# Triangular inverse of a DeltaNet chunk: substitution in the two 16x16 diagonal blocks only, the block below them by two TensorE products

**Profile.** The page is one execution under the profiler, slowest core; times in us unless marked ns, Lnnn a source line. Parts: engine busy times, 40 slices in busy tenths (PEclk is TensorE's granted clock), DMA queues, the critical chain, the costliest instruction groups (busy, mean ns, idle before and its releaser), DMA issues. The chain is left out here.

```text
span 1975.9 us, 33011 instructions
## 1 busy us (share of the span) xinstructions
PE 1083.5 (55%) x12003; PEld 815.9 (41%) x12003; DVE 1319.8 (67%) x3525; ACT 605.1 (31%) x1222; POOL 801.7 (41%) x679
## 2 busy tenths in 40 slices
PE   2324554564455322229999937666422219999940
PEld 1113433343344322228877714333322217887730
DVE  3599898889885544427777749889544426887742
ACT  1323222231211000026777612112000006776620
POOL 2223323403311377735666620000067763666540
PEclk8556655665655555559999966566555559999975
DMA  4420000000000011156766421100011136676637
GB/s 116 136 98 14 2 2 2 2 2 2 2 3 3 12 51 50 50 193 228 256 232 239 172 71 35 43 21 0 0 48 48 48 120 251 238 249 230 222 98 187
DMA packets 105892, 186.69 MB, mean 94 GB/s; under 512 B 18241, under 2 KB 72195, under 8 KB 95747
## 3 DMA queue, kind: packets, MB, share of 16 engines
q1 hardware_dynamic: 86496, 148.57, 22.8%
q0 software_dynamic: 18176, 35.72, 5.3%
q10 hardware_dynamic: 1058, 0.29, 0.1%
HBM read 131.17 MB, written 56.98 MB: 95 GB/s over the span
## 5 line engine op out<-in xcount | busy, mean ns | idle before, releaser
L536 POOL DMA_INDIRECT res<-orow,idt x312 | 335.0, 1074 | 237.9 <-DVE orow L899 146.7
L525 POOL DMA_INDIRECT xs<-ysc,slot_u x256 | 248.1, 969 | 79.8 <-issue 79.8
L892 DVE TENSOR_TENSOR hidl<-hidf,hidh 128x512 fp32r<-128x512 f32 x312 | 212.7, 694 | 53.3 <-ACT hidh L1174 42.0
L1172 ACT ACTIVATE hidf<-ps,wb 128x512 f32<-128x512 f32 x312 | 212.2, 710 | 38.0 <-PE ps L1439 18.9
L1399 PE MATMUL ps<-ident,ysc 128*128 128x128 f32 x128 | 35.2, 438 | 190.1 <-DVE ysc L781 190.1
L1437 PE MATMUL ps<-yTh,wb 128*128 128x512 f32 x312 | 132.8, 426 | 7.7 <-ACT hidh L1174 5.6
L476 POOL TENSOR_TENSOR rn<-ss,neg_half 128x64 f32<-128x64 f32 x8 | 87.7, 10957 | 106.5 <-DVE ss L613 106.5
L1449 PE MATMUL ps<-hidh,wb 128*128 128x512 f32 x312 | 129.8, 416 | 0.0
L1439 PE MATMUL ps<-yTh,wb 128*128 128x512 f32 x312 | 125.1, 401 | 0.0
L1438 PE MATMUL ps<-yTl,wb 128*128 128x512 f32 x312 | 124.9, 400 | 0.0
L1451 PE MATMUL ps<-hidh,wb 128*128 128x512 f32 x312 | 123.2, 395 | 0.0
(11 more groups left out here) (225 smaller groups left out, 2882.9 us busy)
## 6 DMA issues: line engine op xcount, KB each, us to landing
wb<-wblob SPq DMA_DIRECT2D x78, 1032.0 KB
xt<-xs SPq DMA_DIRECT2D x78, 288.0 KB
wblob<-hl SPq DMA_DIRECT2D x16, 512.0 KB, 2.9
hidf<-res SPq DMA_DIRECT2D x16, 512.0 KB, 4.8
ysc<-res SPq DMA_DIRECT2D x16, 512.0 KB, 5.3
res<-orow,idt POOLq DMA_INDIRECT x312
xs<-filler SPq DMA_DIRECT2D x17, 288.0 KB, 3.6
x<-in_hidden SPq DMA_DIRECT2D x64, 64.0 KB, 2.0
```

The source lines that it names most:

```text
L525: pool.indirect_dma_start(xs[:, :], bass.IndirectOffsetOnAxis(slot_u[:, g % 2, k, n:n + 1], 0), ysc[:, g % 2, n, :], None).then_inc(sm(f"s ...
L536: pool.indirect_dma_start(res[m][:, :], bass.IndirectOffsetOnAxis(idt[:, t % IR, j:j + 1], 0), orow[:, t % 2, j, :], None, bounds_check=2 ...
L892: ve.tensor_tensor(hidl[:, t % 2, c, :], hidf[:, c, :], hidh[:, t % 2, c, :].bitcast(F32), ALU.subtract)\
L1172: ins = act.activation(hidf[:, c, :], ps[:, c, :], ACT.Gelu_apprx_tanh, bias=b_col)
```

**Old kernel.**

| what | value |
|---|---|
| median of 3 runs | 1981.42 us (1969.51 to 1984.27) |
| the profiled execution, its own time | 1977.65 us |
| its span in the trace | 1975.9 us |
| VectorE (DVE) busy over the span | 1319.8 us, 67% |
| TensorE matmul (PE) busy over the span | 1083.5 us, 55% |
| ScalarE (ACT) busy over the span | 605.1 us, 31% |
| GpSimd (POOL) busy over the span | 801.7 us, 41% |
| mean granted TensorE clock | 0.677 of full speed |

**Task.**

```python
def step(S, xs):
    qc, kc, vc, bc = xs
    kb = kc * bc[:, None]
    A = jnp.tril(kb @ kc.T, -1)
    U = solve_triangular(eye + A, vc * bc[:, None] - kb @ S, lower=True)
    o = qc @ S + jnp.tril(qc @ kc.T) @ U
    return (S + kc.T @ U, o)
...
x = x + _L0_attn_a_ref(_layernorm(x, axis=-1), ...)
x = x + _L0_ffn_ref(_layernorm(x, axis=-1), ...)
x = x + _L0_attn_b_ref(_layernorm(x, axis=-1), ...)
x = x + _L0_ffn_ref(_layernorm(x, axis=-1), ...)
```

**Modification.** Rows 16 to 31 of the substitution are no longer done on VectorE. After row 15, t_p holds the inverses X and Y of the two diagonal blocks, and zeros below. The block below them is Y N X, with N the negated lower block. VectorE transposes t_p into t_c in slot 17 (it was slot 32) and its left 16 columns, turned the other way round, into a new tile x_n in slot 18. TensorE computes one 32x32 by 32x16 product for each of the 128 systems (slot 19), ScalarE copies the result out of PSUM, TensorE computes a second product for each system (slot 21), and VectorE adds it to t_c. The four applications of t_c move to slots 22, 24, 26 and 28 of one iteration, and the transposes of wk to slots 26, 27, 28 and 30. The waits follow the new order.

```diff
@@ -183,7 +183,8 @@
         n_p = sb1("n_p", [C, C])
         t_p = sb1("t_p", [C, C])
         prod = sb1("prod", [2, SUB, SUB])
-        prod2 = sb1("prod2", [SUB, C])
+        x_n = sb1("x_n", [BPB, HEADS, C])
+        nx = sb1("nx", [BPB, HEADS, SUB])
         t_c = sb1("t_c", [BPB, HEADS, C])
 
         u = sb1("u", [2, BPB, HEADS * DV])
@@ -297,9 +298,9 @@
 
         L_VAR, L_RSTD, L_Y, L_T, L_CONV = 1, 2, 4, 9, 32
         A_PROJ, A_NORM, A_KN, A_R, A_KQT, A_GRAM = 0, 8, 20, 22, 26, 33
-        B_INV, B_TC = 1, 32
+        B_INV, B_TC, B_NX, B_MERGE = 1, 17, 19, 21
         C_STEP = 10
-        UW = ((34, 37), (9, 13))
+        UW, WT = (22, 24, 26, 28), (26, 27, 28, 30)
         POST = (17, 1)
         SLOTS = 42
@@ -652,26 +653,18 @@
 
                     ve.wait_ge(s("d_gp"), (g + 1) * CG)
                     ve.transpose(n_p[:, :, :], n_c[:, :, :, :].rearrange("p n h j -> p j (n h)")).then_inc(s("d_np"), 1)
-                if 1 <= i < C and step == 0:
+                if 1 <= i < SUB and step == 0:
                     if i == 1:
                         ve.wait_ge(s("d_np"), g + 1)
                     else:
                         ch.wait(marks["row"])
-                    if i < SUB:
-                        ins = ve.tensor_tensor(prod[:, :, 0:i, 0:i], diagonal_blocks(t_p, i, "lm -> ml"),
-                                               bc(diagonal_blocks(n_p, i, "row"), 2, i), ALU.mult)
-                    else:
-                        t_ml = t_p[:, 0:i, 0:SUB].rearrange("p l m -> p m l")
-                        n_row = n_p[:, 0:i, i:i + 1].rearrange("p l a -> p a l").to_broadcast([P, SUB, i])
-                        ins = ve.tensor_tensor(prod2[:, :, 0:i], t_ml, n_row, ALU.mult)
+                    ins = ve.tensor_tensor(prod[:, :, 0:i, 0:i], diagonal_blocks(t_p, i, "lm -> ml"),
+                                           bc(diagonal_blocks(n_p, i, "row"), 2, i), ALU.mult)
                     marks["prod"] = ch.mark(ins)
-                if 1 <= i < C and step == 1:
+                if 1 <= i < SUB and step == 1:
                     ch.wait(marks["prod"])
-                    if i < SUB:
-                        ins = ve.tensor_reduce(diagonal_blocks(t_p, i, "row out"), prod[:, :, 0:i, 0:i], AXX, ALU.add)
-                    else:
-                        ins = ve.tensor_reduce(t_p[:, i, 0:SUB], prod2[:, :, 0:i], AXX, ALU.add)
-                    marks["row"] = ch.mark(ins)
+                    marks["row"] = ch.mark(ve.tensor_reduce(diagonal_blocks(t_p, i, "row out"), prod[:, :, 0:i, 0:i],
+                                                            AXX, ALU.add))
 
             def stage_b(g, t):
                 if t == B_TC:
@@ -679,6 +672,14 @@
                     if g >= 1:
                         ve.wait_ge(s("d_uwp"), g * CG)
                     ve.transpose(t_c[:, :, :, :].rearrange("p n h i -> p i (n h)"), t_p[:, :, :]).then_inc(s("d_inv"), 1)
+                if t == B_TC + 1:
+                    ve.transpose(x_n[:, :, :, 0:SUB].rearrange("p n h x -> p x (n h)"),
+                                 t_p[:, :, 0:SUB].rearrange("p i x -> p x i")).then_inc(s("d_xn"), 1)
+                if t == B_MERGE:
+                    ve.wait_ge(s("d_xnx"), g + 1)
+                    low = t_c[:, :, :, SUB:C].rearrange("p n h x -> p (n h) x")
+                    ve.tensor_tensor(low, low, ps[:, BK_B, :].rearrange("p (k x) -> p k x", x=SUB), ALU.add)\
+                        .then_inc(s("d_tc"), 1)
 
             def stage_c(g, t):
                 c, k = divmod(t, C_STEP)
@@ -747,6 +748,7 @@
             for h in range(2):
                 ch.link(ve.tensor_reduce(mcol[:, h, :], by_head[:, h], AXX, ALU.add))
                 ve.tensor_reduce(head_of[:, h, 0:1], mcol[:, h, :], AXX, ALU.add).then_inc(s("masks"), 1)
+            ve.memset(x_n[:, :, :, SUB:C], 0.0)
             ve.memset(S[:, 0], 0.0).then_inc(s("d_S"), 1)
             for i in range(-3, B + 1):
                 for t in range(SLOTS):
@@ -1090,12 +1092,15 @@
                     act.copy(oq[:, at % 2].rearrange("p n (a d) -> p (n a) d", d=2 * DV), ps[:, 0:4, QS0:QS0 + 2 * DV])\
                         .then_inc(s("d_oq"), 1)
 
-            def apply(g, late, t):
-                for k in range(2):
-                    if t == UW[late][k]:
-                        applied(g, 2 * late + k)
-                    if t == UW[late][k] + 2:
-                        turned_w(g, 2 * late + k)
+            def stage_b(g, t):
+                if t == B_NX:
+                    act.wait_ge(s("d_nxp"), g + 1)
+                    act.copy(nx[:, :, :, :].rearrange("p n h x -> p (n h x)"), ps[:, BK_B, :]).then_inc(s("d_nx"), 1)
+                for c in range(CG):
+                    if t == UW[c]:
+                        applied(g, c)
+                    if t == WT[c]:
+                        turned_w(g, c)
 
             def post(g, half, t):
                 k = t - POST[half]
@@ -1125,9 +1130,8 @@
                         post(i - 1, 1, t)
                     if 0 <= i < B:
                         post(i, 0, t)
-                        apply(i, 1, t)
                     if 0 <= i + 1 < B:
-                        apply(i + 1, 0, t)
+                        stage_b(i + 1, t)
                     if 0 <= i + 2 < B:
                         stage_a(i + 2, t)
                     if 0 <= i + 3 < B:
@@ -1255,8 +1259,8 @@
                         pe.wait_ge(s("d_kqv"), g * BPB + n - 1)
                     if n == 0:
                         pe.wait_ge(s("d_kqTs"), 2 * g)
-                    if n == 1 and g >= 2:
-                        pe.wait_ge(s("d_uw"), (g - 2) * CG + 2)
+                    if n == 1 and g >= 1:
+                        pe.wait_ge(s("d_uw"), (g - 1) * CG)
                     pe.matmul(ps[:, bank, 0:NPROJ], hS[:, n // 2, n % 2].rearrange("p j t -> p (j t)"), w_all[:, :],
                               start=True, stop=True).then_inc(s("d_proj"), 1)
                 for z in range(2):
@@ -1282,16 +1286,33 @@
                                             skip_group_check=True)
                     ins.then_inc(s("d_gram"), 1)
 
-            def apply(g, late, t):
-
-                for k in range(2):
-                    c = 2 * late + k
+            def stage_b(g, t):
+
+                def each_block(left, right, rows):
+                    for n in range(BPB):
+                        for h in range(HEADS):
+                            k0 = (n * HEADS + h) * SUB
+                            for q in range(Q):
+                                r = slice(C * q, C * q + rows)
+                                ins = pe.matmul(ps[rows_of(q), BK_B, k0:k0 + SUB], left[r, n, h, 0:C], right(r, n, h),
+                                                start=True, stop=True, skip_group_check=True)
+                    return ins
+
+                if t == B_NX:
+                    pe.wait_ge(s("d_inv"), g + 1)
+                    pe.wait_ge(s("d_kqv"), min(g + 2, B) * BPB)
+                    pe.wait_ge(s("d_uw"), g * CG)
+                    each_block(n_c, lambda r, n, h: t_c[r, n, h, SUB:C], C).then_inc(s("d_nxp"), 1)
+                if t == B_MERGE:
+                    pe.wait_ge(s("d_xn"), g + 1)
+                    pe.wait_ge(s("d_nx"), g + 1)
+                    each_block(x_n, lambda r, n, h: nx[r, n, h, :], SUB).then_inc(s("d_xnx"), 1)
+                for c in range(CG):
                     at = g * CG + c
-                    if t == UW[late][k]:
+                    if t == UW[c]:
                         pe.wait_ge(s("d_R"), g + 1)
-                        pe.wait_ge(s("d_inv"), g + 1)
+                        pe.wait_ge(s("d_tc"), g + 1)
                         pe.wait_ge(s("d_uw"), at)
-                        pe.wait_ge(s("d_kqv"), min(g + 2 + late, B) * BPB)
                         for n in range(2):
                             for h in range(HEADS):
                                 k0 = (n * HEADS + h) * RH
@@ -1300,10 +1321,11 @@
                                                     R[rows_of(q), g % 2, 2 * c + n, h, :], start=True, stop=True,
                                                     skip_group_check=True)
                         ins.then_inc(s("d_uwp"), 1)
-                    if t == UW[late][k] + 2:
+                    if t == WT[c]:
                         pe.wait_ge(s("d_uw"), at + 1)
                         pe.wait_ge(s("d_wTs"), at)
-                        pe.wait_ge(s("d_o"), g * CG + max(c - 1, 0))
+                        if g >= 1:
+                            pe.wait_ge(s("d_o"), (g - 1) * CG + CG - 1)
                         pe.transpose(ps[:, BK_O, 0:P], wk[:, c % 2].rearrange("p n d -> p (n d)"), ident[:, :])\
                             .then_inc(s("d_wT"), 1)
@@ -1336,7 +1358,7 @@
                                                 skip_group_check=True)
                         ins.then_inc(s("d_kv"), 1)
                     pe.wait_ge(s("d_o"), at)
```

(2 more changed lines are left out.)

**Outcome.** The kernel needs nearly the same time, 0.42% more.

The changed kernel takes 1984.2 us (median of 42 runs) where the kernel before took 1975.04 us (42 runs): a ratio of 1.0042, 95% interval 1.0027 to 1.0057. It is slower by 0.4%, 8 to 9 us, where 1875 us was forecast. The profiled execution took 2001.33 us, longer than each of the 42 runs, so its later phases are not read against those of before. The DeltaNet phase can be: its last write of vp starts at 653.1 us, 9 us later than the 643.9 us of before.

A forecast was written before the change was run, and what follows sets the result against it. VectorE was taken to bound the DeltaNet phase: 20 us net off an iteration, 5 us taken back, so about 15 us over 7 intervals, 105 us plus 2, giving 1875 us; range 1838 to 1920 us in 8 cases of 10.

The forecast's parts named there:

- The amounts on VectorE: Per group: 16 multiplies and 16 reductions off, 21.7 us; half a transpose (1.0 us) and the merge (0.69 us) on.
- VectorE sets the pace: DeltaNet phase: VectorE, busy 45.25 of 50 us, bounds the iteration, so its net 20 us less of 60 shortens it.
- one lump of 5 us: Taken back per iteration for the transpose, product, copy, product, merge chain (about 15 us) and the no longer hidden GpSimd rsqrt.
- TensorE has the room: 29 of 66.7 us become 41: Per iteration, TensorE can take two new products of 5.5 to 6 us each, 11 to 12 us a group.
- The iterations in which weights are prepared gain almost nothing: At 50 to 100 us VectorE is busy 26.86 of 50 while DMA is at 0.41; almost no gain there.
- The sentence for the other side: Both products hold up the in-order TensorE queue; 22 us of waits per iteration use up the gain: 1995 us; slower 0.02.

The follow-up runs named there:

- the one with wide products: The changed kernel with each product replaced by four 128x128 matmuls of 512, 512, 512 and 256 columns, merge adding zero times the result: 1918.2 us, ratio 0.9651.

**Why the prediction was wrong.**

The main cause: TensorE's queue took the place of the rows. The change takes 20 us of work an iteration off VectorE, net. With rows 16 to 31 left out and nothing in their place the kernel gained 73 us (ratio 0.963). The two products that replace them, 1024 TensorE instructions for each of 8 groups, took all of it back: with each cut to a single matmul the changed kernel was 0.037 of the time faster, 73 us (ratio 0.967 against 1.0042). An iteration of the pipeline took 69.6 us before, 60.2 us without the rows, and 71.7 us with the change.

Point by point:

- The amounts on VectorE (21.7 us off, 1.7 us on in each group) were nearly right. Its busy time fell by 152 us, 19 us a group; 160 us was forecast.
- "VectorE sets the pace", and so the 20 us come off the iteration: this step failed, and it accounts for about 10 of the 17 us an iteration by which the forecast missed. VectorE was busy 90% of the stage, but in slots 13 to 31 its rows stood in front of two other things that were nearly as long. One is on GpSimd: a power of 11.0 us gives rn, and kn, the normalised keys on VectorE, waits for its end; from the clamp before the power to kn it is 13.15 us with the rows and without them. With the power computed for a quarter of its elements, the kernel without rows gained another 42 us (ratio 0.942). I saw this power and put it into one lump of 5 us together with the chain of products, where alone it costs 4.7 us an iteration of the kernel without rows. The other is the TensorE work of slots 20 to 41: without the rows VectorE waits 89 us for TensorE between 140 and 590 us, where it waited 27 us before. No run took this second one away. So the gross gain of the rows was 9.4 us an iteration, not 20.
- "TensorE has the room: 29 of 66.7 us become 41": this is the second step that failed, and with the lump of 5 us for the chain it makes up the other 6 to 7 of the 17 us: the products with their chain cost 11.5 us an iteration. Their work was less than forecast (3.8 and 4.0 us against 5.5 to 6 each, and 63 us in all by PE's busy time), but with the stops they took 5.3 and 8.1 us in one iteration. But the free time of an engine in order is free only if nothing that waits for it is queued behind. From the start of the second product VectorE has little left to do; it waited 7.2 us for the second product, 6.0 us for the output projection and 8.0 us for the state product in one iteration, and 145 us for TensorE between 140 and 590 us, where it had waited 27 us before.
- The forecast left out that the products are many instructions. Each is 512 in the trace (256 matmuls and 256 weight loads), and TensorE used them up faster than they came: the changed kernel has 35 stops of over 1 us for which the profile shows no wait, 60 us in all, in the products and in the work behind them, where the kernel before has 3. The same matmuls in a loop, so that a quarter of the instructions stands in the stream, took 42 us less than written out (1954.9 against 1996.9 us), with 5 stops in place of 28. The trace of before has such a stop too, in the middle of an application of t_c (1.80 us, up to 307.92 us), and I passed over it. The Trainium skill, "Advanced Engine Details and Errata", section "ISA Cache", says that a line of this cache is 16 KB and holds 256 instructions; the trace agrees with the spacing of the stops (256 instructions from 321.31 to 325.32 us) and with the packets of the instruction queue (32 more for 8192 more instructions, 2.11 MB in 129). It gives no time for bringing in a line. Here a line came every 4.0 us while small matmuls used one up in 1.9 us.
- "The iterations in which weights are prepared gain almost nothing" came out so for the change (60.3 to 59.0 us), but not for the reason given: without the rows and the products the same iteration took 50.8 us. It was not held by the weights.
- The sentence for the other side named what happened: both products hold up the TensorE queue, and the waits, 22 us an iteration, eat the gain of 20; it gave 1995 us. The mechanism is the one measured, but that its time comes near is partly luck: gain and loss are both about half of what it says (9.4 and 11.5 us). The measured ratio lies within 1% of the kernel before, to which the prediction gave a chance of 0.03, and slower had 0.02; both were far too small.

The gain vanishes in these amounts, an iteration: 20 us of VectorE work net off; 9.4 us of time without the rows; 11.5 us of time back from the products, their chain and the new slots. Of the last, the slots, the transpose and the merge seem small: the changed kernel with single matmuls and the kernel before without rows differ by 0.4 us an iteration and 0.004 in the ratio, with intervals that overlap. But the granted clock of the first was higher in this stage (0.69 against 0.62), which may hide a part of what they cost. How the 11.5 us divide between stops, work and queueing is not shown to the end: putting the same matmuls into a loop was worth 42 us, 5.6 us an iteration.

**What to carry to other kernels.**

In a kernel whose engines run in a fixed order, a busy share of 90% does not say what the engine's work is worth: look in each stage for the next longest chain behind it (here 13.15 us from clamp to kn, whatever stood between) and count the gain only down to that. Time on a half-idle engine in order is priced by who waits behind it, not by its free share. Count small TensorE instructions as well as their microseconds: 256 of them, written out, were used up in half the time that the next 256 took to come, and the same matmuls in a loop took 42 us less. An fp32 matmul of the program counted four times here, as two matmuls and two weight loads. And read the granted clock of the stage, not of the whole execution, beside each experiment: between the changed kernel and the one with wide products it differed by 0.15, over the whole execution by 0.03.

**What the runs showed of the hardware.**

- TensorE stopped for 1 to 2 us once in 256 instructions where small ones stood side by side: 128 weight loads and 128 matmuls of the second product took 1.9 us, and the next ones started 4.0 us after the first. Behind the stops of one iteration work starts again at 317.28, 321.31, 325.32, 329.07 and 333.05 us, every 3.8 to 4.0 us. After 7.3 us of idle time 227 pairs ran before the first stop, and after 12.6 us (in the first group) all 256 of the product. The stops are marked "issue" in the profile and mostly stand between two instructions of the same line.
- The instruction queue moved one packet of 16 KB for 256 instructions: 32 more for 8192 more instructions, and 24 fewer (105 against 129) where a loop kept 6144 out of the stream. In the loop 256 matmuls took 4.31 us without such a stop, at a granted clock of 0.50.
- A matmul of the trace of 32x32 by 32x16, four quadrants in turn, cost 14.4 ns with its weight load written out (3.27 us for 227) and 16.8 ns in the loop (4.31 us for 256), 17 and 20 cycles at 1.2 GHz (granted clock 0.50 in both stretches); a matmul of the program is two of them. The Trainium skill, "TensorEngine Tiling (Array Packing)", section "Instruction Overhead", gives an overhead of about 60 cycles for each matmul; the measured interval is about a third of it for a matmul of the trace and about two thirds for one of the program, for matmuls that go to four quadrants in turn.
- The power on GpSimd took 11.0 us for 128x64 elements, 2.9 us for the 128x16 of ro and 1.64 us for 128x8: 0.17 to 0.21 us for each element of a partition.
